# Weight matrices stored by the host as ten chunks in their order on chip

### What is the reference?

```python
x = x + attn(layernorm(x), Wq, Wk, Wv, Wo)       # 32 heads of 32, 8 KV heads, rope, causal
x = x + fake_quant(layernorm(x)) @ fake_quant(ctx_4096)
x = x + ffn_q8_8(layernorm(x), weight, bias)     # fixed point, floor after the product

def attn(x, Wq, Wk, Wv, Wo):
    q = (x @ Wq).reshape(b, t, 32, 32).transpose(0, 2, 1, 3)
    k = (x @ Wk).reshape(b, t, 8, 32).transpose(0, 2, 1, 3)
    v = (x @ Wv).reshape(b, t, 8, 32).transpose(0, 2, 1, 3)
    q, k = rope(q), rope(k)                      # first and second 16 of each head's 32 are paired
    attn = softmax(causal(q @ repeat(k, 4).T / sqrt(32)))
    return (attn @ repeat(v, 4)).transpose(0, 2, 1, 3).reshape(b, t, 1024) @ Wo
```

### Which lines change?

The host stores the four matrices as one array of ten chunks, each laid out as 128 partitions x 8 KB in the order in which it lies on chip, the columns of Wk and Wq already permuted. A chunk is then one transfer, where it was two with runs of 512 B, and one step on each of ScalarE and VectorE, also for the five permuted chunks, which had four. The semaphores count chunks.

```diff
-    w_src = [wk, wv] + [wq[:, 256 * c:256 * c + 256] for c in range(4)] + [wo[:, 256 * c:256 * c + 256] for c in range(4)]
-    NCH = len(w_src)
-    PERMUTED = [c == 0 or 2 <= c < 6 for c in range(NCH)]
-    W_AT = np.cumsum([0] + [4 if p else 1 for p in PERMUTED]).tolist()
+    NCH = 10
...
         def load_weight(eng, c):
-            for n in range(2):
-                eng.dma_start(wst[:, c % 2, n, :, :],
-                              w_src[c][:, P * n:P * n + P].rearrange("(k p) c -> p k c", p=P)).then_inc(w_in[c % 2], 16)
-
-        def weight_parts(c, hl):
+            eng.dma_start(wst[:, c % 2, :, :, :], weights[c]).then_inc(w_in[c % 2], 16)
+
+        def weight_part(c, hl):
 
             reg, tile = (wkv, 2 * c) if c < 2 else (wq_sb, 2 * (c - 2)) if c < 6 else (wo_sb, 2 * (c - 6))
-            src = wst[:, c % 2, :, :, :]
-            if not PERMUTED[c]:
-                return [(reg[:, hl, tile:tile + 2, :, :].rearrange("p n k c -> p (n k c)"),
-                         src.rearrange("p n k c -> p (n k c)"))]
-            return [(reg[:, hl, tile + n, :, 64 * f:64 * f + 64].rearrange("p k (h i) -> p k h i", h=HG),
-                     src[:, n, :, :].rearrange("p k (h f i) -> p k h f i", h=HG, f=2)[:, :, :, f, :])
-                    for n in range(2) for f in range(2)]
+            return reg[:, hl, tile:tile + 2, :, :].rearrange("p n k c -> p (n k c)")
+
+        def weight_raw(c):
+            return wst[:, c % 2, :, :, :].rearrange("p n k c -> p (n k c)")
...
             def weight_high(c):
-                act.wait_ge(w_in[c % 2], 32 * (c // 2 + 1))
-                for dst, src in weight_parts(c, 0):
-                    nc.scalar.activation(dst, src, ACT.Copy, scale=W_SCALE).then_inc(w_hi, 1)
+                act.wait_ge(w_in[c % 2], 16 * (c // 2 + 1))
+                nc.scalar.activation(weight_part(c, 0), weight_raw(c), ACT.Copy, scale=W_SCALE).then_inc(w_hi, 1)
...
             def weight_low(c):
-                for n, ((dst, src), (high, _)) in enumerate(zip(weight_parts(c, 1), weight_parts(c, 0))):
-                    dve.wait_ge(w_hi, W_AT[c] + n + 1)
-                    nc.vector.scalar_tensor_tensor(dst, src, W_SCALE, high, ALU.mult, ALU.subtract).then_inc(w_lo, 1)
+                dve.wait_ge(w_hi, c + 1)
+                nc.vector.scalar_tensor_tensor(weight_part(c, 1), weight_raw(c), W_SCALE, weight_part(c, 0), ALU.mult,
+                                               ALU.subtract).then_inc(w_lo, 1)
...
+def packed_weights(inputs):
+
+    wq, wk, wv, wo = (np.asarray(inputs["L0_attn_W" + n]) for n in "qkvo")
+
+    def chunks(w, halves_first):
+        tiles = w.reshape(KT, P, -1, P)
+        if halves_first:
+            tiles = tiles.reshape(KT, P, -1, HG, 2, HALF).swapaxes(3, 4).reshape(KT, P, -1, P)
+        return tiles.transpose(2, 1, 0, 3).reshape(-1, 2, P, KT, P).transpose(0, 2, 1, 3, 4)
+
+    return np.ascontiguousarray(np.concatenate([chunks(wk, True), chunks(wv, False), chunks(wq, True), chunks(wo, False)]))
```

More of the change, by code:

```diff
@@ L62, with build @@
 ST_ROWS = QK_ROWS + 2
-def build(nc, x, ctx_in, wq, wk, wv, wo, s1, z1, s2, z2, ffn_wt, ffn_b, rope_t, ident_t, half_t, causal_t, out):
+def build(nc, x, ctx_in, s1, z1, s2, z2, ffn_wt, ffn_b, weights, rope_t, ident_t, half_t, causal_t, out):
     x_tiles = x.rearrange("b (t p) d -> p (b t) d", p=P)
@@ L421, in weight_high @@
             def weight_high(c):
-                act.wait_ge(w_in[c % 2], 32 * (c // 2 + 1))
-                for dst, src in weight_parts(c, 0):
-                    nc.scalar.activation(dst, src, ACT.Copy, scale=W_SCALE).then_inc(w_hi, 1)
+                act.wait_ge(w_in[c % 2], 16 * (c // 2 + 1))
+                nc.scalar.activation(weight_part(c, 0), weight_raw(c), ACT.Copy, scale=W_SCALE).then_inc(w_hi, 1)
             def next_weight(c):
                 if c + 2 < NCH:
-                    act.wait_ge(w_lo, W_AT[c + 1])
+                    act.wait_ge(w_lo, c + 1)
                     load_weight(act, c + 2)
@@ L522, in _ @@
             rope_high(11)
-            act.wait_ge(w_lo, W_AT[NCH])
+            act.wait_ge(w_lo, NCH)
             def ctx(i, e, visit):
@@ L1182, in first_k_tile @@
             def first_k_tile():
-                pe.wait_ge(w_hi, W_AT[1])
+                pe.wait_ge(w_hi, 1)
                 pe.wait_ge(xt_hi, NT)
@@ L1187, in first_k_tile @@
                     if n == 1:
-                        pe.wait_ge(w_lo, W_AT[1])
+                        pe.wait_ge(w_lo, 1)
                         pe.wait_ge(xt_lo, NT)
@@ L1200, in v_tile @@
             def v_tile(t):
-                pe.wait_ge(w_lo, W_AT[2])
+                pe.wait_ge(w_lo, 2)
                 if t >= 2:
@@ L1280, in _ @@
             for n in range(4, 12):
-                pe.wait_ge(w_lo, W_AT[2 + (n - 4) // 2 + 1])
+                pe.wait_ge(w_lo, 2 + (n - 4) // 2 + 1)
                 pe.wait_ge(rope_mul, n - 1)
@@ L1570, in causal_rows @@
     return out
-INPUTS = ["x", "ctx_4096", "L0_attn_Wq", "L0_attn_Wk", "L0_attn_Wv", "L0_attn_Wo", "L0_xattn_x1_scale",
+INPUTS = ["x", "ctx_4096", "L0_xattn_x1_scale",
           "L0_xattn_x1_zp", "L0_xattn_x2_scale", "L0_xattn_x2_zp", "L0_ffn_weight", "L0_ffn_bias"]
+def packed_weights(inputs):
[6 more added lines that the diff above has]
+    return np.ascontiguousarray(np.concatenate([chunks(wk, True), chunks(wv, False), chunks(wq, True), chunks(wo, False)]))
 def kernel(**inputs):
@@ L1583 @@
     arrays["L0_ffn_weight"] = np.ascontiguousarray(arrays["L0_ffn_weight"].T)
+    arrays["weights"] = packed_weights(inputs)
     arrays["rope"] = rope_tables()
```

### What did one profiled run look like?

The page is one execution under the profiler, slowest core; times in us unless marked ns, Lnnn a source line. Parts: engine busy times, 40 slices in busy tenths (PEclk is TensorE's granted clock), DMA queues, the critical chain, the costliest instruction groups (busy, mean ns, idle before and its releaser), DMA issues.

```text
span 581.4 us, 10379 instructions
## 1 busy us (share of the span) xinstructions
PE 478.5 (82%) x3794; PEld 266.7 (46%) x3794; DVE 404.0 (69%) x1019; ACT 327.4 (56%) x395; POOL 259.9 (45%) x242
## 2 busy tenths in 40 slices
PE   2698989487789888889788989988798999876676
PEld 2366734133345454445444555545443544444333
DVE  5776476564688788887886787797439655867446
ACT  2644234200577766686667888888943631555433
POOL 5020114223377778877775455455651743220000
PEclk9999998779899999999979999999999999987899
DMA  9823275422201110111113222202355110000005
GB/s 309 257 88 103 89 196 164 147 89 86 89 2 48 47 47 20 32 44 47 48 37 119 92 92 93 70 35 83 113 206 222 58 37 2 0 1 1 37 38 218
DMA packets 42644, 50.94 MB, mean 88 GB/s; under 512 B 3936, under 2 KB 32352, under 8 KB 42592
## 3 DMA queue, kind: packets, MB, share of 16 engines
q1 hardware_dynamic: 25808, 41.79, 21.5%
q10 hardware_dynamic: 16784, 8.46, 5.2%
HBM read 40.67 MB, written 9.44 MB: 86 GB/s over the span
## 4 chain that ended last, share of the span: by engine, by line
PE 33%; DVE 26%; DMA 12%; POOL 10%; issue 8%; ACT 8%; SPq 2%; ACTq 0%; POOLq 0%; DVEq 0%
PE ps L1350 9%; DMA rope_scratch<-s1reg 7%; DVE ps L779 6%; PE ps L1455 4%; PE ps L1178 4%; DVE stat L722 4%; PE ps L1412 3%; DMA qstack<-rope_scratch 3%; DVE s1reg L796 3%; POOL s1reg L1110 3%; PE ps L1238 2%; PE ps L1253 2%; PE ps L1206 2%; SPq L326 2%; PE ps L1219 2%
## 5 line engine op out<-in xcount | busy, mean ns | idle before, releaser
L779 DVE CUSTOM_DVE_ANT_0 ps<-ps,causal 128x512 f32<-128x512 f32 (+3 forms) x256 | 119.9, 510 | 42.2 <-PE ps L1219 41.0
L1178 PE MATMUL ps<-xT,wqx 128*128 128x512 f16 x384 | 101.0, 402 | 3.5 <-DVE s1reg L769 3.5
L1110 POOL TENSOR_TENSOR s1reg<-s1reg 128x1280 f16<-128x1280 f32 x32 | 83.7, 2615 | 29.6 <-ACT s1reg L507 29.6
L1219 PE MATMUL ps<-kreg,qstack 96*128 96x512 f16 (+3 forms) x256 | 69.6, 314 | 32.3 <-DVE mt L779 25.5
L1350 PE MATMUL ps<-wo_reg,xT 128*128 128x512 f16 x384 | 92.5, 379 | 3.5 <-DVE wqx L812 3.2
L500 ACT ACTIVATE s1reg<-ps 128x1280 f32<-128x1280 f32 x64 | 78.9, 1232 | 20.7 <-PE ps L1240 19.5
L507 ACT ACTIVATE s1reg<-s1reg 128x1280 f16<-128x1280 f32 x64 | 81.3, 1270 | 2.0
L1238 PE MATMUL ps<-qstack,kreg 98*128 98x512 f16 (+3 forms) x256 | 58.9, 307 | 8.8 <-DMA qstack<-mrow 7.4
L1099 POOL TENSOR_TENSOR wkv<-wkv 128x128 f32<-128x128 f32 x64 | 35.2, 550 | 58.0 <-DVE rcp L802 57.9
L796 DVE TENSOR_TENSOR s1reg<-s1reg 128x1280 f16<-128x1280 f32 x32 | 52.8, 1650 | 9.7 <-ACT s1reg L507 8.9
L1219 PEld LDWEIGHTS ps<-kreg,qstack 96*128 96x128 f16 x256 | 23.3, 98 | 76.1 <-DVE mt L779 66.0
(11 more groups left out here) (122 smaller groups left out, 765.1 us busy)
## 6 DMA issues: line engine op xcount, KB each, us to landing
s1reg<-in_ctx SPq DMA_DIRECT2D x16, 512.0 KB, 4.9
qstack<-rope_scratch SPq DMA_DIRECT2D x48, 128.0 KB, 2.5
rope_scratch<-s1reg SPq DMA_DIRECT2D x40, 128.0 KB
qstack<-in_x SPq DMA_DIRECT2D x8, 512.0 KB, 5.4
s1reg<-in_L_attn_Wq ACTq DMA_DIRECT2D x8, 512.0 KB, 5.0
s1reg<-in_L_attn_Wo ACTq DMA_DIRECT2D x8, 512.0 KB, 5.5
s1reg<-in_x SPq DMA_DIRECT2D x16, 256.0 KB, 2.9
out<-s1reg SPq DMA_DIRECT2D x7, 512.0 KB, 2.7
```

Of the source, the lines that this page charges most:

```text
L779: nc.vector.tensor_tensor_reduce(ps[:, 3 + e, 0:n], ps[:, 3 + e, 0:n], causal[:, T - n:T], 1.0, LOWEST, ALU.add, ALU.max, mt[:, 2 * hp + e ...
L1110: nc.gpsimd.tensor_tensor(pl[:, j % 2, :], ebuf[:, j % 2, :], ph[:, j % 2, :], ALU.subtract).then_inc(pl_done[1], 1)
L1178: last = mm(out_ap, w(ws, k), xT[:, xs, KT * b + k, :], start=(k == 0 and n == 0), stop=(k == KT - 1 and n == 2))
L1219: mm(ps[:, 3 + e, 0:P * (qt + 1)], qstack[0:QK_ROWS, one(slot + (2 * hp + e)), P * qt:P * qt + P], kstack[0:QK_ROWS, one(G), 0:P * (qt + 1 ...
```

### What were the times without the change?

| what | value |
|---|---|
| median of 3 runs | 587.36 us (585.15 to 591.3) |
| the profiled execution | 583.33 us, its span 581.4 us |
| busy TensorE matmul, VectorE, ScalarE, GpSimd | 82%, 69%, 56%, 45% of the span |
| DMA packets | 42644, 50.94 MB, of them 32352 of 512 B to under 2 KB and 3936 under 512 B |
| queue of ScalarE (eight of the weight chunks) | 16784 packets, 8.46 MB |

### What happened to the run time?

Change in run time: +0.59%.

The kernel with the packed chunks took 589.97 us (median of 22 runs, 586.22 to 594.18) beside 586.55 us before (22 runs, 582.92 to 592.34): ratio 1.0059, 95% interval 1.0034 to 1.0084. It is slower by some half a per cent, where 588.4 us and no change had been forecast.

A forecast was written before the change was run, and what follows sets the result against it. The prediction took the first 150 us to be bound by a serial chain over VectorE and ScalarE, then scratch round trips. Lost overlap of +3 us less 2 us from transfers gave +1 us: 588.4 us, range 584 to 592.5 us.

The forecast's parts named there:

- the sum of +1 us: Whole kernel: +3 us for the steps less 2 us from the transfers, read as no change; within 1% had chance 0.80.
- The steps, forecast at +3 us: Chain to the first rotated query tile: single steps lose the ScalarE and VectorE overlap, 1.06 us per chunk; +3 us for all.
- lost overlap of Wk: Wk's permuted chunk, in one step instead of four: overlaps with other work and should cost some 0.7 us.
- a step that was already slow: Low step in the second Wq chunk on the chain, already slow before; counted, without its own size, in the +3 us.
- The transfers, forecast at -2 us: Two scratch transfers meeting loads of Wo: a third of the 6.1 us lost to contention, 2 us, comes back.
- The way to slower that was named: Scratch reads: long packets hold them up another 3.7 us, with the +3 us giving 594 us; slower by over 1%: 0.12.

### Why the forecast of no change held, and where its steps missed

The forecast was 588.4 us and a change within 1%; the kernel took 589.97 us, 3.4 us more than before. The range held it and the direction (slightly later) was that of the sum, but the sum of +1 us was too small: one term came out smaller than forecast, and one cost was not in it. With the terms as measured, the sum at the first undisturbed scratch write is 2.72 + 0.55 - 1.23 = 2.04 us.

**Main cause.** ScalarE makes the high half of a weight chunk and VectorE the low half from it. In four small steps VectorE began after the first of them; in one step it waits for all. On the chain of waits that ends in the first exponential of attention a chunk takes 1.92 + 2.29 = 4.21 us instead of 0.64 + 2.50 = 3.14 us, and the first query tile is rotated 2.72 us later. That this is what made the kernel slower is shown by the packed kernel with four steps put back: on one chip it took 585.95 us (0.9931 of before, interval 0.9898 to 0.9964), the packed kernel with one step 589.75 us (1.0013, interval 0.998 to 1.0046). With one step and the old transfers it took 590.84 us (1.0035, interval 1.0001 to 1.0068). A least-squares fit over 105 runs of time against mean granted clock, with a level for each kernel, puts the packed kernels with one step and with four 3.3 us apart at one clock (standard error 0.6).

**The steps, forecast at +3 us.** The prediction summed the lost overlap of Wk and of three chunks of Wq, less one transfer issue and a step that was already slow. This held: +2.72 us. Wk was forecast at 0.7 us, and the second key tile is rotated 0.70 us late (39.85 us, before 39.15 us), though only 0.44 us of that was there at the first key tile. The chunk at 69 us cost 1.07 us more, that at 76 us 0.54 us, as its low steps had been slow before (3.05 us), and that at 81 us 0.41 us: 1.09 us more for the steps, 0.68 us less for one transfer issue instead of two ahead of them. The Trainium skill, page "Perfetto Trace Analysis", section "Optimizing Scalar/DVE Operations", says: "If Scalar/Vector aren't saturated, but are causing bubbles on other engines, breaking up instructions may allow work to be completed sooner." The trace agrees: VectorE was idle for 7.8 us in front of the four single steps of Wq, and before for 3.7 us in front of the sixteen small ones.

**Not forecast: a meeting with GpSimd, +0.55 us.** The prediction put nothing here. GpSimd adds up the rotated tile and then takes the low part, 1.28 us and 1.17 us when undisturbed. Before, the low step of the first Wo chunk (89.33 us) fell on the second of them, which took 2.65 us; after, it starts at 90.60 us, just before the first one, which took 3.31 us. Together 4.48 us instead of 3.93 us. The Trainium skill, page "SBUF — State Buffer", section "SBUF: two separate sides", says that a VectorE instruction with two inputs from SBUF and a GpSimd one that reads SBUF hold a shared port in turns, for a whole instruction. The trace agrees: VectorE's step ends at 92.89 us and GpSimd's addition, begun at 90.71 us, 1.1 us after that.

**The transfers, forecast at -2 us: the term that was mis-sized.** Rotated tiles are written to a scratch in HBM and read back; of the first query tile, write and reads run beside loads of Wo. A third of the 6.1 us that they lost to this was to come back, as the loads lose their short packets; the two transfers became 0.74 and 0.49 us shorter, 1.23 us in all, a fifth. The view of the transfers, first 150 us (queue: packets, MB, share of 16 engines' time), first before, then after:

```profile
q10 hardware_dynamic: 16784, 8.46, 20.0%
```

```profile
q10 hardware_dynamic: 1296, 8.45, 15.7%
```

Packing left a thirteenth of the packets, but four fifths of the time that they took. And packing alone did not give the 1.23 us; the time goes with how long after the issue of a load of Wo the write begins:

| kernel | load issued | write begins | write and reads |
|---|---|---|---|
| before | 91.66 us | 93.70 us | 5.93 + 5.97 = 11.90 us |
| packed, four steps in five chunks | 90.68 us | 92.74 us | 7.11 + 5.68 = 12.79 us |
| packed, four steps in three chunks | 93.64 us | 95.69 us | 6.77 + 5.85 = 12.62 us |
| one step, old transfers | 94.78 us | 97.71 us | 5.88 + 6.42 = 12.30 us |
| after (packed, one step) | 94.05 us | 96.97 us | 5.19 + 5.48 = 10.67 us |

Where the write begins some 2.0 us behind the issue, the packed kernels took longer than the kernel before; where it begins 2.9 us behind, the packed kernel took less than the one with the old transfers, in two more traces too (11.10 and 10.52 us). In the kernel after, the write begins 2.9 us behind, before 2.0 us. So the sign of this term was right in part by luck. That the distance is the reason is a reading of these traces; no run moved the write alone.

**What that leaves.** At the first scratch write that meets no load of Wo the kernel is 1.98 us late (3.27 us less 1.23 us, and 0.06 us of small ends). By the first exponential it is 1.35 us late, as the later transfers, without any load beside them, were together 0.6 us shorter (with one step and the old transfers 0.9 us shorter, so that is no gain of the packing); two more traces of the same kernel had 1.64 and 1.57 us. At one granted clock the fit over 105 runs gives a loss of 2.4 us (standard error 0.4). The rest of the 3.4 us first measured can't be put down to a piece of the trace: the same pair measured twice more gave ratios of 1.0013 and 1.0019, and the part behind the first exponential, 5.6 us longer in the trace after, goes with stretches of a lower granted clock and not with the steps (431.4 us with one step and the old transfers, 431.0 us before).

**The way to slower that was named, long packets holding up the scratch reads for another 3.7 us, did not happen**: the reads of the first query tile took 5.48 us instead of 5.97 us. Something like it happened to the write when the four steps were put back into the packed kernel: 7.11 us instead of 5.93 us.

### What carries over to other kernels?

Fewer, larger instructions were no gain where two engines work in a relay: the second one waits for the whole step of the first, so count the first piece's time and not the busy time. Better host layouts and coarser steps are separate decisions; here the coarser step was not worth keeping. The new layout with the old four steps was 0.7% faster than before as measured (interval 0.3 to 1.0%), but its trace shows only 0.5 us of that, and at one granted clock the fit leaves 0.9 us (standard error 0.5), so a gain from the layout itself is not shown beyond doubt. When a profile after shows a large difference far from the change, compare the granted clock of that stretch before looking for a mechanism.

### What was not expected of the hardware?

- An earlier start did not mean an earlier end of a transfer. With four steps in the packed kernel the first query tile's write started 0.96 us earlier than before (92.74 against 93.70 us) and took 7.11 us against 5.93 us, ending 0.2 us later: a load of Wo, issued at 90.68 us in that kernel, ran beside it, as one issued at 91.66 us did before.
- The part of the kernel that the change doesn't touch took between 431 and 440 us in the seven traces, at granted clocks of 0.97 to 0.95 there. That spread is more than the change is worth; over 105 runs the fit gives 2.6 us per 0.01 of mean clock.
- The three packed kernels had a higher mean granted clock than the two with the old transfers, 0.9556 (45 runs, standard error 0.0008) against 0.9512 (60 runs, 0.0009). At 2.6 us per 0.01 that would be worth 1.2 us. Whether the packed transfers cause it stays open.
